# Unread bf16 products in TensorE's waits of a macaron block: two feed-forward fronts, a seam, and attention's operands

## The diff under test

A helper `keep_clock` issues products of a 128 x 128 bf16 tile of ones with itself, spread to 512 columns, into a bank that nobody reads before it is written anew. It is called in four places: 24 times ahead of the first transposes of `a_`, 100 times behind the last expert block of `a_`, 56 times in attention behind the values and ahead of the wait for the operands, and 46 times ahead of the first transposes of `b_`. The tile of ones, which existed before, is now made first among GpSimd's constants.

```diff
+IDLE_FRONT, IDLE_TAIL, IDLE_EXTEND = (24, 46), 100, 56
...
+def keep_clock(pe, bank, ones, times):
+
+    for _ in range(times):
+        pe.matmul(bank.rearrange("p (a b) -> p a b", b=P), ones, ones.unsqueeze(1).broadcast_to([P, 4, P]), start=True,
+                  stop=True, skip_group_check=True)
...
+                    nc.gpsimd.memset(tri_b[:, 1, :], 1.0).then_inc(made, 1)
                     count_up(const("iota_j"), [[1, NB]], 0, 0)
...
                     count_up(apart[:, :], [[1, P]], 0, -1)
-                    nc.gpsimd.memset(tri_b[:, 1, :], 1.0).then_inc(made, 1)
...
                 if first:
+                    pe.wait_ge(made, 1)
+                keep_clock(pe, psum[:, 0, :], tri_b[:, 1, :], IDLE_FRONT[not first])
+                if first:
                     pe.wait_ge(ident_loaded, 16)
                 for k in range(KD):
                     turn_tokens(0, k)
...
                 block_down(NB - 1, experts[NB - 1])
+                if first:
+                    keep_clock(pe, psum[:, 0, :], tri_b[:, 1, :], IDLE_TAIL)
...
                 pe.wait_ge(vx_done, TT)
+                keep_clock(pe, psum[:, BANK_CTX, :], tri_b[:, 1, :], IDLE_EXTEND)
                 pe.wait_ge(extended[0], EXTEND)
                 for k in range(U2):
                     max_scores(0, 0, k, ALL)
```

More of the change, by code:

```diff
@@ L102, in build @@
         ffn(nc, "a_", True, (wqkv, bqk, mask_b, ident_b, wqkv_in, bqk_in, maskq_in), x, xt, ident, psum, *ffn_in)
-        attention(nc, x, xt, ident, psum, wqkv, bqk, mask_b, ident_b, bv_in, bo_in, wout_in, aug_in,
+        attention(nc, x, xt, ident, tri_b, psum, wqkv, bqk, mask_b, ident_b, bv_in, bo_in, wout_in, aug_in,
                   signals)
@@ L1035, in _, with attention @@
                         normalise_apply(nc, x, 0, TT, moments, rstd, 0, xt_attn, 0, xt_done)
-def attention(nc, x, xt, ident, psum, wqkv, bqk, mask_b, ident_b, bv_in, bo_in, wout_in, aug_in, signals):
+def attention(nc, x, xt, ident, tri_b, psum, wqkv, bqk, mask_b, ident_b, bv_in, bo_in, wout_in, aug_in, signals):
     with ExitStack() as ctx:
```

## The program it belongs to

```python
# x: (4, 512, 256); T = 2048 tokens, D = 256
x = x + 0.5 * ffn(layernorm(x))      # "a_": shared part of 352 units + 8 experts of 176, top 2
x = x + attention(layernorm(x))      # 16 heads of 16, ALiBi bias, causal
x = x + 0.5 * ffn(layernorm(x))      # "b_": the same weights as "a_"

def ffn(h):
    scores = sigmoid(h @ gate_w.T)
    w, idx = top_k(scores, 2);  w = w / (w.sum(-1) + 1e-20) * 2.5
    shared = (silu(h @ shared_wg.T) * (h @ shared_wu.T)) @ shared_wd.T
    routed = sum_k w[k] * expert[idx[k]](h)
    return shared + routed
```

## The kernel as it stood

| | us |
|---|---|
| median of 3 runs | 786.74 (783.56 to 787.08) |
| profiled execution, its own time | 781.05 |
| its span | 779.2 |
| TensorE (PE) busy | 606.5 (78%) |
| VectorE (DVE) busy | 414.9 (53%) |
| ScalarE (ACT) busy | 292.1 (37%) |
| GpSimd (POOL) busy | 279.1 (36%) |
| first product of PE after the start | 10.55 |
| PE idle ahead of attention's first transposes | 27.76 |
| PE idle ahead of the first scores, released by the load of `qx` | 14.84 |
| PE idle ahead of the first transposes of `b_` | 6.74 |

### Its profile

The page is one execution under the profiler, slowest core; times in us unless marked ns, Lnnn a source line. Parts: engine busy times, 40 slices in busy tenths (PEclk is TensorE's granted clock), DMA queues, the critical chain, the costliest instruction groups (busy, mean ns, idle before and its releaser), DMA issues. The chain is left out here.

```text
span 779.2 us, 12412 instructions
## 1 busy us (share of the span) xinstructions
PE 606.5 (78%) x4106; PEld 485.4 (62%) x4106; DVE 414.9 (53%) x1016; ACT 292.1 (37%) x691; POOL 279.1 (36%) x253
## 2 busy tenths in 40 slices
PE   3698779999406479699979988899596878999960
PEld 3587679899304356467556746665375767899950
DVE  6428934544285566455745535470473594444426
ACT  3254125555201034334433434256143521555530
POOL 3265667777309100100010000000033765777760
PEclk9989899999857689899989998999878988999995
DMA  8224123353436905450625170500012411333338
GB/s 240 69 83 117 41 68 103 106 173 102 153 122 221 154 2 182 63 82 17 190 37 82 47 189 10 83 1 3 14 51 82 138 29 28 106 105 103 102 98 314
DMA packets 50597, 76.18 MB, mean 98 GB/s; under 512 B 6528, under 2 KB 28896, under 8 KB 50528
## 3 DMA queue, kind: packets, MB, share of 16 engines
q1 hardware_dynamic: 42352, 54.74, 26.8%
q0 software_dynamic: 7808, 20.61, 8.7%
q10 hardware_dynamic: 384, 0.13, 0.1%
HBM read 46.23 MB, written 29.10 MB: 97 GB/s over the span
## 5 line engine op out<-in xcount | busy, mean ns | idle before, releaser
L1533 DVE TENSOR_REDUCE peak<-psum 128x1 f32<-128x128 f32 (+3 forms) x256 | 112.5, 485 | 88.5 <-PE psum L1351 84.2
L1348 PE MATMUL psum<-kx,qx 127*128 127x256 f32 (+2 forms) x256 | 90.1, 411 | 16.0 <-DMA qx<-extended_qk 14.8
L1270 ACT ACTIVATE probs<-psum 128x896 f32<-128x896 f32 x64 | 58.7, 917 | 53.1 <-PE psum L1375 53.0
L451 POOL TENSOR_TENSOR b_wglo<-raw,b_wghi 128x704 fp32r<-128x704 f32 x1 | 1.7, 1684 | 173.9 <-ACT b_wghi L519 173.9
L1372 PE MATMUL psum<-qx,kx 128*128 128x512 f32 (+1 forms) x128 | 45.4, 438 | 22.5 <-DMA qx<-neg_peak 18.9
L1348 PEld LDWEIGHTS psum<-kx,qx 127*128 127x128 f32 x256 | 47.3, 206 | 18.8 <-issue 15.0
L1233 POOL TENSOR_TENSOR x<-x,bo 128x1024 f32<-128x1024 f32 (+1 forms) x4 | 9.4, 2344 | 133.3 <-DVE xt L163 133.2
L114 PE MATMUL psum<-a_eguhi,a_xnlo 128*128 x156 | 48.5, 352 | 3.2 <-issue 1.7
L114 PE MATMUL psum<-b_eguhi,b_xnlo 128*128 x156 | 47.8, 348 | 3.2 <-DVE b_xnlo L931 1.5
L1351 PE MATMUL psum<-mask_b,ident_b 128*128 128x128 bf16 x256 | 50.0, 237 | 0.0
L1401 PE MATMUL psum<-probs,vx 128*32 128x128 f32 (+3 forms) x512 | 39.9, 462 | 1.7 <-DVE peak L1533 1.7
(11 more groups left out here) (352 smaller groups left out, 1848.6 us busy)
## 6 DMA issues: line engine op xcount, KB each, us to landing
extended_qk<-qkhi SPq DMA_DIRECT2D x32, 256.0 KB, 2.3
kx<-extended_qk SPq DMA_DIRECT2D x16, 384.0 KB, 9.0
qx<-extended_qk SPq DMA_DIRECT2D x16, 384.0 KB, 10.9
extended_qk<-qklo SPq DMA_DIRECT2D x16, 256.0 KB, 2.0
raw<-in_wg SPq DMA_DIRECT2D x16, 176.0 KB, 2.4
raw<-in_wu SPq DMA_DIRECT2D x16, 176.0 KB, 2.5
raw<-in_wd SPq DMA_DIRECT2D x16, 176.0 KB
x<-in_x SPq DMA_DIRECT2D x4, 512.0 KB, 6.8
```

What stands on the lines that cost most here:

```text
L1270: nc.scalar.activation(pr[:, off[0]:off[2]], psum[:, BANK_EARLY[s % 2]:BANK_EARLY[s % 2] + 2, :] .rearrange("p a c -> p (a c)")[:, 0:off[2 ...
L1348: pe.matmul(psum[:, bank, col:col + keys], qx[u][0:PEAK_ROW, t * UH + j, i * P:(i + 1) * P], kx[u][0:PEAK_ROW, j, 0:keys], start=col == 0, ...
L1533: last = nc.vector.reduce_max(peak[:, at:at + 1], psum[:, ring[m % len(ring)], col:col + (i + 1) * P], AX_X)
```

## Timing with the edit

Change in run time: +0.71%.

The changed kernel took 789.83 us (median of 20 runs, 782.95 to 798.52); the kernel before took 783.55 us beside it (median of 20, 777.69 to 795.92). The ratio is 1.0071, with a 95% interval of 1.0040 to 1.0102: 0.7% slower, or 3.1 to 8.0 us of 783.55.

A forecast was written before the change was run, and what follows sets the result against it. The prediction took the end of a wait, not TensorE's work, to bound the kernel where the change acts. Its terms, -1.7 - 0.5 - 1.0 + 2.8 = -0.4 us, led to 786.0 us, between 781.5 and 789.8.

The forecast's parts named there:

- The second front: Before the second feed-forward layer's first transposes: 46 products outlast the wait; 3.8 us late, 1 us returned, a loss of 2.8.
- The seam ahead of attention: Between the last expert block and attention: 100 products keep the clock high for the projections; 45% chance, 1.7 us expected gain.
- The first front: Ahead of the first transposes of `a_`: faster transposes gain 1 us; behind them VectorE's moments set the pace.
- Attention's operands: In attention's wait of 14.84 us: 56 products fit, and only the start of VectorE's 32 maxima moves, gaining 0.5 us.
- The sum: Whole kernel: the terms of the four places, -1.7 - 0.5 - 1.0 + 2.8, give -0.4 us.
- the slower case: Whole kernel: the second feed-forward layer's delay stands, the clock falls ahead of attention and nothing else pays: 789.5 us.

## Looking back

### Why the prediction was wrong

The main cause of the loss is that the 46 products ahead of the second feed-forward layer's first transposes last longer than the wait that they fill. They take 10.09 us; without them the first operands are ready 5.95 us after the layer's start. The transposes start at 9.92 us instead. The last place of that front where TensorE waits long for its data, the second half of the third chunk's transposes, comes 3.1 us late: 38.69 us after the layer's start, where it was 35.59. With the same change and 24 products there, which take 5.34 us, the ratio to the kernel before was 1.0020 (0.9984 to 1.0056) instead of 1.0071 (1.0040 to 1.0102), and that place came 4.1 us sooner. Nine unread statistics of VectorE that made it 2.6 us late, without any product, took the kernel to 1.0030 (0.9996 to 1.0063); 92 products in this front alone made it 12.9 us late and took the kernel to 1.0251 (1.0203 to 1.0299). The 3.1 us are the lower end of the measured loss of 3.1 to 8.0 us; whether anything besides them was lost stays open.

- **The second front, +2.8 us: right.** The prediction took the transposes to start 3.8 us late and to win 1 us back by running faster. They started 4.0 us late, the transposes took 1.04 us instead of 1.97, and 3.1 us remained. It also held that VectorE's twelve statistics stand behind the split of those transposes and so pass the delay on; all four traces with a delay show it at the third chunk: 3.1 us late with the whole change, 2.8 with the 46 products alone, 2.6 with the unread statistics, 12.9 with 92 products.
- **The seam ahead of attention, -1.7 us: this step failed.** The prediction gave the high clock a 45% chance to outlive a gap of 4 to 6 us behind the 100 products. The gap measured 6.81 us: the products took 21.76 us, 0.216 us each and not 0.22 to 0.24, and the wait from the last expert product to the transposes was 28.40 us in this execution and 27.76 before. The granted clock was 0.50 again at the end of it, and the transposes took 1.94 us in all three traces with these products (gaps of 6.50 to 6.81 us). Idle stretches of 6.74 and 6.95 us in the trace before had ended at the low clock as well, so with the gap sized rightly the term is nothing. A gap of 4 to 6 us would for the most part have lost it too in the changed kernel's execution: the products ended at 227.49 us, and the granted clock was 0.96 between 230 and 232 us and 0.50 from there. On the pace of the products, the Trainium skill, "TensorE: Matmul & The Clock Gate", section "Wait — 56ns, not 53.3ns?", gives 215.7 ns from start to start for 512 columns at the high clock; the trace agrees: 45 such steps in 10.09 us less the last product's 0.38 us are 0.216 us each.
- **The first front, -1.0 us: failed.** The transposes did fall from 1.94 to 1.06 us, but they started at 10.98 us instead of 10.55, because the first load of `x` landed later. The gain was gone further on: the second half of the third chunk's transposes of that layer started at 39.89 to 40.90 us in the three traces with these products, and at 39.76 to 40.76 us in the five without. In one of the three, with only the second front's products left out, the transposes took 1.94 us as before. The prediction named VectorE's pace and booked the gain nevertheless.
- **Attention's operands, -0.5 us: right in direction, short in size at this place.** From the first scores to the end of the maxima it took 13.55 us instead of 14.63, and 13.55 and 13.57 in the two other traces with these products. The prediction let only the start of the 32 maxima move; it came 0.4 us sooner behind the first scores, and the maxima themselves took 12.82 us instead of 13.52. In the profiled execution of the changed kernel the next wait for `qx` was 1.3 us longer and took this back; in the two other traces it was not. That the gain reaches the end is not shown.
- **The sum, -0.4 us: wrong in sign.** The seam and the first front, booked at 2.7 us of gain together, gave nothing that the runs can show. Without the credits for the seam and the first front the same terms give +2.8 - 0.5 = +2.3 us. The measured interval begins at 3.1 us, so even this is short. What the three places other than the second front cost together was 0.15% with the 46 products taken out (interval -0.21 to +0.51%), and 0.20% (-0.16 to +0.56%) with 24 in their place. Whether that is a loss at all stays open. The prediction added its sum to 786.74 us, the median of three executions of the kernel before; twenty gave 783.55. So 786.0 us forecast and 789.83 measured look closer than they are, and that the slower case, with the second front's delay and no gain elsewhere, was put at 789.5 us is in part luck: 2.8 us above 783.55 would be 786.4.

The profiled executions lie 10 us apart, and 8.0 us of that stand behind the front: from the second half of the third chunk's transposes to the end it took 194.3 us in the changed kernel's execution and 186.3 before. The chain of waits shows part of it in a stretch of 90 products of the shared part, here in the trace before and in that of the changed kernel:

```profile
600.12 12.35 PE psum L114 x90
```

```profile
603.21 13.90 PE psum L115 x90
```

In the changed kernel's execution the granted clock was 0.58 between 607 and 609 us and 0.57 between 609 and 611. The same 90 products also took 13.90 us with 24 products in the second front alone and 13.88 with 92 alone, and 12.34 to 12.36 in the other five traces. All three traces with the longer stretch have products in the second front; two more that have them show the short one, with 46 alone and with the whole change and 24 (187.0 and 186.4 us to the end). A rival of the overrun is therefore left: that products in the second front now and then bring on a fall of the clock in later work. The runs neither show it nor rule it out. Two things speak against a regular cost: the ratios with 24 products there, 0.9996 (0.9958 to 1.0033) alone and 1.0020 (0.9984 to 1.0056) in the whole change, and that the kernel before, without any products, spreads with its clock as well. Of 35 of its executions the fastest took 777.82 us at a mean granted clock of 0.900, the slowest 792.38 us at 0.881.

### What to carry to other kernels

Products that keep the clock up must end before the data arrive, and so shortly before that the clock does not fall in between. Size them by the shortest wait that the place has, and look for the bracket of the next instruction: if it shows no wait any more, the filler is on the critical path. Behind such products gaps of 0.6 to 2.4 us kept the clock here, and gaps of 3.15 us and of 6.5 us and more lost it. Before filling a wait, ask what the faster work behind it would release. Here a faster TensorE behind a filled wait was worth 0.8 to 1.1 us in its stage at best, and products that made their stage start 4.0 us late cost 3.1 us of it.

### What was not expected of the hardware

- The clock that products have bought can be gone again before it is used. In the first front the 24 products took 8.08 us in one execution and 6.85 in another (the run without the second front's products), so the clock rose sooner in the second; there it had fallen before the transposes came, 3.15 us after the products, and they took 1.94 us. Up to there the two kernels have the same instructions, so a count that fits in one execution can miss in another.
- Narrow products did not hold it in one place. In the changed kernel's second front the 24 logits products of 8 columns began 0.11 us apart at 569 us and were 0.21 us apart from 570 us on; the gate products behind them started at the low clock, 0.63 us each, as without the change. Elsewhere such products ran 0.11 us apart to their end (from 28.53 to 31.21 us in the trace before), so this is no rule.
- In the three traces with products in the first front VectorE's first statistics, which wait for the first load of `x`, started at 4.92 to 4.95 us; in the five without they started at 4.46 to 4.68. The cause is open.
